# On-chip table lookups of a DLRM tower: one fp32 product in place of two fp32r products

## The chip, the cores and the metric

The kernel runs on one core of a Trainium2 chip. The metric is the device time of one execution in microseconds. Times here are medians of several executions; the rows come from one profiled execution of the kernel.

## What is computed

For 512 samples the reference looks up one row of 128 numbers in each of 26 tables, forms all pairwise dot products of the 27 vectors (26 rows and the dense features), and feeds the dense features, the 351 products and the dense features again into three layers.

```python
e = jnp.stack([tbl_0[ids[:, 0]], ..., tbl_25[ids[:, 25]]], axis=1)      # 512 x 26 x 128
combined = jnp.concatenate([dense_features[:, None, :], sparse_features], axis=1)
interactions = jnp.einsum('bfd,bgd->bfg', combined, combined)
interactions_flat = interactions[:, iu, ju]                             # 351 pairs
z = jnp.concatenate([dense_features, interactions_flat], axis=1)
h = jnp.concatenate([z, r_dense_features], axis=1)
h = jnp.maximum(h @ W_top1 + b_top1, 0.0)                               # 607 x 512
h = jnp.maximum(h @ W_top2 + b_top2, 0.0)                               # 512 x 256
y = h @ W_top3                                                          # 256 x 1
```

## The kernel before

The samples go in four tiles of 128 (NT = 4). Every instruction of every engine stands in an order written out by hand; semaphores tie the engines together.

**Two ways to look up.** Nineteen of the 26 tables are read with an indirect DMA each per tile (L287, issued by POOL): 76 gathers in all, one after the other, 19 for each of the four tiles. The rows of two tiles fit into the tile `rows`, so POOL waits with tile 2 until PE has turned all of tile 0 (`x_turned`), and with tile 3 until tile 1 is turned. The other seven tables (K = 7, those with 1000 rows) are loaded whole (L214, issued by SP, 500 KB each) as 125 partitions of 8 rows, and the rows of all 512 samples are taken from them on the chip by products with a matrix of zeros and ones. Four tables have a place in `table` at a time (TB = 4).

**One on-chip lookup i.** PE spreads the ids of the table over 125 partitions (L306, fp16), ACT copies them to SBUF (`widen`, L639). For each of the eight rows c of a partition the ids are compared with the number of the row, which gives `hot`, 125 x 512 ones and zeros: DVE does six or seven of the eight (L530, `by_vector`), ACT the rest in two steps (L623 `distance`, L627 `hot`). The table goes to the products in two parts: `table_hi`, the table rounded to fp32r by a cast of ACT (L620), and `table_lo`, the rest that DVE subtracts (L533), in fp32r too. PE then sums eight products of 512 columns with `table_hi` (L320) and eight with `table_lo` (L324) into one bank of PSUM, and `small_summed` counts the lookup. ACT copies the bank out (`copy_small`, L635). `hot`, `table_hi` and `table_lo` are double-buffered (q = i % 2): marking for lookup i waits for `small_summed` of lookup i - 2.

**What SP loads, in order:** the ids, tables 0 and 1, dense features, tables 2 and 3, two 128 x 512 parts of W_top1, then tables 4, 5 and 6, each once `hi_ready` and `lo_ready` say that its place is free, then the rest of W_top1 in 26 pieces (`w_pairs`, L244), W_top2, the biases and W_top3 (`weights_loaded`), then dense features of tiles 2 and 3.

**Order on PE.** `spread_ids`, then for i = 0 to 6 `look_up(i)`, with the gathered rows of tile 0 turned in groups in between (`turn_group`, L339, transposes of 128 x 128: one group of four behind each of lookups 1 to 4, the last two groups, four rows together, behind lookup 5). Then per tile t: `interact(t)`, 64 fp32 products of two samples each (L366) in eight shares over three banks, which DVE (L551) and ACT (L664) empty into `gram`; then `finish_tile(t)`, which picks the pairs out of `gram` (L393), turns them (L400), computes the layers (L381, L406, L415, and L423 one tile later) and turns the groups of the next tile in between (L339). In tile 0 DVE and ACT begin to empty the banks when all weights have landed (`weights_loaded`); from the fourth share on, PE waits for an emptied bank.

Of the kernel before, what the change touches and what calls it, by code (L numbers as in the profile page):

```python
# [4 lines left out]

F32 = mybir.dt.float32
F32R = mybir.dt.float32r
F16 = mybir.dt.float16
I32 = mybir.dt.int32
ALU = mybir.AluOpType  # L10
# [5 lines left out]
def dlrm_tower(nc, dense, ids, tables, W_top1, b_top1, W_top2, b_top2, W_top3, out):  # L16
# [11 lines left out]
    B, D = dense.shape  # L28
# [7 lines left out]
    TB = 4  # L36
# [8 lines left out]
    TC = 8  # L45
# [3 lines left out]
    TR = tables[small[0]].shape[0] // TC  # L49
# [30 lines left out]
    def pair_start(f):  # L80
        return f * (F - 1) - f * (f - 1) // 2
# [15 lines left out]
    with ExitStack() as ctx:  # L97
        def sb(name, shape, dt=F32):
            return ctx.enter_context(nc.sbuf_tensor(name, shape, dt))
# [4 lines left out]
        def sem(name):  # L104
            return ctx.enter_context(nc.semaphore(name))
# [9 lines left out]
        pick = sb("pick", [P, K, TR], F16)  # L115
        ids_wide = sb("ids_wide", [TR, K * B])
        table = sb("table", [TR, TB, TC * D])
        table_hi = sb("table_hi", [TR, 2, TC * D], F32R)
        table_lo = sb("table_lo", [TR, 2, TC * D], F32R)
        distance = sb("distance", [TR, 2, B])  # L120
        hot = sb("hot", [TR, 2, TC, B], F32R)
        small_rows = sb("small_rows", [D, K * B])
        rows = sb("rows", [P, 2, F, D])
        xt = sb("xt", [D, P, S])
# [23 lines left out]
        small_bank = [g_bank[2 - (K - 1 - i) % 2] for i in range(K)]  # L148
# [24 lines left out]
        ids_wide_ready = sem("ids_wide_ready")  # L173
        table_loaded = [sem(f"table_loaded{n}") for n in range(TB)]
        act_warm = sem("act_warm")
        hi_ready = sem("hi_ready")
        lo_ready = sem("lo_ready")
        distance_ready = sem("distance_ready")
        hot_ready_v = sem("hot_ready_v")
        hot_ready_s = sem("hot_ready_s")  # L180
        small_summed = sem("small_summed")
# [29 lines left out]
        @block.sync  # L211
        def _(sp):
            def load_table(i):
                sp.dma_start(table[:, i % TB, :], tables[small[i]].rearrange("(p c) d -> p (c d)", c=TC),  # L214
                             ).then_inc(table_loaded[i % TB], 16)

            def load_dense(t):
                sp.dma_start(rows[:, t % 2, F - 1, :], dense.rearrange("(p t) d -> t p d", p=P)[t],
                             ).then_inc(dense_loaded[t % 2], 16)


            by_tile = ids.rearrange("(p t) f -> p t f", p=P)
            sp.dma_start(ids_sb[:, 0, :], by_tile[:, 0, :]).then_inc(ids_loaded, 16)
            sp.dma_start(ids_sb[:, 1:NT, :], by_tile[:, 1:NT, :]).then_inc(all_ids_loaded, 16)
            load_table(0)
            load_table(1)
            load_dense(0)
            load_dense(1)
            for i in range(2, TB):
                load_table(i)  # L230
            sp.dma_start(w1_first[:], W_top1[0:D, :]).then_inc(w1_loaded, 16)
            sp.dma_start(w1_last[:], W_top1[D + PAIRS:D + PAIRS + D, :]).then_inc(w1_loaded, 16)
            for i in range(TB, K):

                sp.wait_ge(hi_ready, i - TB + 1)
                sp.wait_ge(lo_ready, i - TB + 1)
                load_table(i)
            for k in range(ZC):

                for a, b, at in chunks[k]:  # L240
                    for f in (a, b):
                        n = F - 1 - f
                        first = D + pair_start(f)
                        sp.dma_start(w1_pairs[at:at + n, k, :], W_top1[first:first + n, :],  # L244
                                     ).then_inc(weights_loaded, 16)
                        at += n
            sp.dma_start(w2[:], W_top2.rearrange("(c p) n -> p c n", c=C1)).then_inc(weights_loaded, 16)
            with nc.allow_non_contiguous_dma(reason="columns of a few hundred words, once"):
                sp.dma_start(b1[:], b_top1.rearrange("(c p) -> p c", c=C1)).then_inc(weights_loaded, 16)
                sp.dma_start(b2[:], b_top2.rearrange("(c p) -> p c", c=C2)).then_inc(weights_loaded, 16)  # L250
                sp.dma_start(w3[:], W_top3.rearrange("(c p) o -> p (c o)", c=C2)).then_inc(weights_loaded, 16)
            for t in range(2, NT):

                sp.wait_ge(x_turned, NX * (t - 1))
                load_dense(t)
            sp.wait_ge(y_ready, NT)
            sp.dma_start(out.rearrange("n o -> o n"), y[:].rearrange("o p t -> o (p t)")).then_inc(y_stored, 16)
            sp.wait_ge(y_stored, 16)
# [34 lines left out]
        def _(pe):  # L293
# [14 lines left out]

            def look_up(i, q):

                pe.wait_ge(hi_ready, i + 1)
                if i >= 2:

                    pe.wait_ge(small_copied, i - 1)
                for c in range(TC):
                    if c < by_vector[i]:
                        pe.wait_ge(hot_ready_v, sum(by_vector[:i]) + c + 1)
                    else:
                        pe.wait_ge(hot_ready_s, TC * i - sum(by_vector[:i + 1]) + c + 1)
                    pe.matmul(small_bank[i][:, 0:B], table_hi[:, q, c * D:c * D + D], hot[:, q, c, :],  # L320
                              start=(c == 0), stop=False)
                pe.wait_ge(lo_ready, i + 1)
                for c in range(TC):
                    mm = pe.matmul(small_bank[i][:, 0:B], table_lo[:, q, c * D:c * D + D], hot[:, q, c, :],  # L324
                                   start=False, stop=(c == TC - 1))
                mm.then_inc(small_summed, 1)

            def turn_group(p, i, g):
# [179 lines left out]
        def _(dve):  # L508
# [11 lines left out]
            dve.wait_ge(ids_t_cleared, 1)  # L520
            nc.vector.tensor_copy(ids_t[0:K, :], x_bank[0][0:K, 0:B]).then_inc(ids_t_ready, 1)

            def split_and_mark(i, q):

                if i >= 2:

                    dve.wait_ge(small_summed, i - 1)
                dve.wait_ge(ids_wide_ready, i + 1)
                for c in range(by_vector[i]):
                    nc.vector.tensor_scalar(hot[:, q, c, :], ids_wide[:, bass.ts(i, B)], row_of[:, c:c + 1], None,  # L530
                                            ALU.is_equal).then_inc(hot_ready_v, 1)
                dve.wait_ge(hi_ready, i + 1)
                nc.vector.tensor_tensor(table_lo[:, q, :], table[:, i % TB, :], table_hi[:, q, :].bitcast(F32),  # L533
                                        ALU.subtract).then_inc(lo_ready, 1)

            def place(t, g):
                dve.wait_ge(x_turned, NX * t + g + 1)
                copy_group(nc.vector.tensor_copy, g).then_inc(x_ready[0], 1)
# [45 lines left out]
                nc.vector.tensor_copy(y[:, :, t], y_out(t)).then_inc(y_ready, 1)  # L584

            for i in range(K):
                split_and_mark(i, i % 2)
                for g in first_groups[i - 1] if i else []:
                    if g % 2 == 0:
                        place(0, g)  # L590
# [20 lines left out]

        @block.scalar
        def _(act):
            def split_and_mark(i, q):

                act.wait_ge(table_loaded[i % TB], 16 * (i // TB) + 16)
                if i >= 2:

                    act.wait_ge(small_summed, i - 1)
                nc.scalar.copy(table_hi[:, q, :], table[:, i % TB, :]).then_inc(hi_ready, 1)  # L620
                act.wait_ge(ids_wide_ready, i + 1)
                for c in range(by_vector[i], TC):
                    nc.scalar.activation(distance[:, c % 2, :], ids_wide[:, bass.ts(i, B)], ACT.Abs,  # L623
                                         bias=row_of[:, c:c + 1], scale=-1.0).then_inc(distance_ready, 1)
                for c in range(by_vector[i], TC):
                    act.wait_ge(distance_ready, TC * i - sum(by_vector[:i + 1]) + c + 1)
                    nc.scalar.activation(hot[:, q, c, :], distance[:, c % 2, :], ACT.Relu, bias=1.0,  # L627
                                         scale=-1.0).then_inc(hot_ready_s, 1)
# [59 lines left out]
            for i in range(K + 1):  # L688
                if i < K:
                    widen(i)  # L690
                    split_and_mark(i, i % 2)
                if i == K:

                    for a in range(H):
                        n, m = F - 1 - a, F - 1 - (H + a)
                        op = nc.scalar.copy(orders[:, a, n + m:n + S], ident[0:S + M, m:S])
                    op.then_inc(orders_ready, 1)
                if i > 0:
                    copy_small(i - 1)
                    for g in first_groups[i - 1]:  # L700
                        if g % 2:
                            place(0, g)
# [27 lines left out]
```

## Time and profile before

| | us |
|---|---|
| median of 3 executions | 126.4 |
| lowest and highest | 126.05, 129.78 |
| the profiled execution | 126.9 |
| its span, first to last instruction | 125.0 |
| busy in the span: PE / DVE / ACT / POOL | 107.5 / 73.0 / 63.6 / 80.7 |

The span lies inside the profiled execution's time; 1.9 us are around it. PE is TensorE (PEld its weight loads, which overlap its matmuls), DVE VectorE, ACT ScalarE, POOL GpSimd, SP SyncE; SPq is SP's queue with the DMAs that it issues. Matmuls are pipelined, so the duration of one is longer than its distance from the next, and a busy PE isn't PE at its peak. L366 is line 366 of the kernel. The granted clock is a share of TensorE's 2.4 GHz.

### The profile page before, as it was taken

The numbers are of one execution on the slowest core, as the hardware profiler recorded it, in microseconds if no ns is written. First come the engines' busy times: TensorE is split into PE (matmuls) and PEld (weight loads), VectorE is DVE, ScalarE is ACT, GpSimd is POOL, SyncE is SP. The second block draws the span as 40 slices with busy tenths as digits, with TensorE's granted clock in tenths as the row PEclk, the third lists the DMA queues.
The fourth block names the chain that finished last, engine by engine and source line by source line (L and its number), as shares of the span: only waits on it lengthen the run. The fifth ranks groups of instructions, "written<-read, shape, count | busy, mean of one in ns | idle before, by whom it ended". The sixth has DMA issues, their size and how long they took to land.

```text
span 125.0 us, 2598 instructions
## 1 busy us (share of the span) xinstructions
PE 107.5 (86%) x987; PEld 92.3 (74%) x987; DVE 73.0 (58%) x226; ACT 63.6 (51%) x174; POOL 80.7 (65%) x87
## 2 busy tenths in 40 slices
PE   0479999987858698589999999999999968899993
PEld 0227766755645466589999899999899868798991
DVE  6469539955973599374854457553377613454222
ACT  4045587595829694153835346645358331355221
POOL 6878788888877877777787878787878783000000
PEclk9999999999999999977999999999999999999999
DMA  1468644444444774212121312121212121000000
GB/s 26 147 164 200 186 152 152 157 163 168 154 149 146 196 188 100 73 46 64 42 63 47 84 42 68 45 63 47 63 42 67 43 63 42 0 5 0 0 5 1
DMA packets 6665, 10.82 MB, mean 87 GB/s; under 512 B 2930, under 2 KB 3954, under 8 KB 6653
## 3 DMA queue, kind: packets, MB, share of 16 engines
q0 software_dynamic: 2432, 4.99, 15.9%
q1 hardware_dynamic: 4221, 5.67, 14.8%
q8 instruction: 8, 0.13, 0.4%
q14 instruction: 4, 0.03, 0.1%
HBM read 10.65 MB, written 0.00 MB: 85 GB/s over the span
## 4 chain that ended last, share of the span: by engine, by line
POOL 62%; issue 19%; PE 14%; DMA 2%; POOLq 1%; ACT 0%; DVE 0%
POOL rows L287 61%; PE g_bank L366 6%; PE h_bank L406 2%; DMA rows<-in_tbl,ids_sb 2%; PE h_bank L415 1%; PE z_bank L415 1%; POOLq L97 1%; PE g_bank L393 1%; PE h_bank L381 1%; POOL gram L276 1%; PE x_bank L339 1%; PE g_bank L423 0%; PE z_bank L393 0%; PE h_bank L423 0%; ACT xt L492 0%
## 5 line engine op out<-in xcount | busy, mean ns | idle before, releaser
L287 POOL DMA_INDIRECT rows<-in_tbl,ids_sb x76 | 78.8, 1036 | 23.0 <-issue 23.0
L366 PE MATMUL g_bank<-xt 128*58 128x52 f32 x512 | 30.3, 222 | 3.1 <-DVE gram L551 2.0
L366 PEld LDWEIGHTS g_bank<-xt 128*58 128x58 f32 x512 | 29.4, 139 | 4.5 <-issue 2.1
L551 DVE COPY gram<-g_bank 26x117 f32<-26x117 f32 (+1 forms) x64 | 16.9, 263 | 16.1 <-PE g_bank L366 13.1
L530 DVE TENSOR_SCALAR hot<-ids_wide,row_of 125x512 fp32r<-125x512 f32 x46 | 19.1, 484 | 9.2 <-ACT ids_wide L639 9.2
L320 PE MATMUL g_bank<-hot,table_hi 125*128 125x512 f32 x56 | 18.0, 450 | 5.8 <-ACT table_hi L620 5.4
L664 ACT COPY gram<-g_bank 26x117 f32<-26x117 f32 (+2 forms) x64 | 15.0, 234 | 15.6 <-PE g_bank L366 15.0
L320 PEld LDWEIGHTS g_bank<-hot,table_hi 125*128 125x128 f32 x56 | 11.0, 207 | 12.1 <-ACT table_hi L620 7.6
L492 DVE COPY xt<-x_bank 128x128 f32<-128x128 f32 (+3 forms) x20 | 11.9, 656 | 6.3 <-PE x_bank L339 6.2
L492 ACT COPY xt<-x_bank 128x256 f32<-128x256 f32 (+2 forms) x16 | 10.1, 686 | 9.8 <-PE x_bank L339 9.8
L324 PE MATMUL g_bank<-hot,table_lo 125*128 125x512 f32 x56 | 14.5, 402 | 0.0
L339 PE MATMUL x_bank<-ident,rows 128*128 128x128 f32 x80 | 12.3, 276 | 1.7 <-DMA rows<-in_tbl,ids_sb 1.7
L620 ACT CAST table_hi<-table 125x1024 fp32r<-125x1024 f32 x7 | 7.3, 1047 | 11.5 <-DMA table<-in_tbl 11.5
L324 PEld LDWEIGHTS g_bank<-hot,table_lo 125*128 125x128 f32 x56 | 10.7, 194 | 2.9 <-DVE table_lo L533 0.6
L406 PE MATMUL h_bank<-zt,w_pairs 120*128 120x128 f32 (+1 forms) x96 | 12.0, 276 | 0.0
L339 PEld LDWEIGHTS x_bank<-ident,rows 128*128 128x128 f32 x80 | 9.3, 141 | 2.9 <-DMA rows<-in_tbl,ids_sb 2.0
L406 PEld LDWEIGHTS h_bank<-zt,w_pairs 120*128 120x128 f32 (+1 forms) x96 | 11.3, 192 | 0.1
L533 DVE TENSOR_TENSOR table_lo<-table,table_hi 125x1024 fp32r<-125x1024 f32 x7 | 8.5, 1218 | 2.2 <-ACT table_hi L620 2.2
L623 ACT ACTIVATE distance<-ids_wide,row_of 125x512 f32<-125x512 f32 x10 | 6.9, 716 | 0.0
L575 DVE TENSOR_SCALAR h<-h_bank,b 128x128 f32<-128x128 f32 x8 | 2.4, 346 | 7.5 <-PE h_bank L406 7.5
L627 ACT ACTIVATE hot<-distance 125x512 fp32r<-125x512 f32 x10 | 5.9, 621 | 0.1
L393 PE MATMUL g_bank<-orders,gram 58*128 58x58 f32 (+8 forms) x36 | 5.4, 277 | 0.1
(67 smaller groups left out, 95.6 us busy)
## 6 DMA issues: line engine op xcount, KB each, us to landing
table<-in_tbl SPq DMA_DIRECT2D x7, 500.0 KB
rows<-in_tbl,ids_sb POOLq DMA_INDIRECT x76, 2.9
w<-in_W_top SPq DMA_DIRECT2D x1, 512.0 KB
rows<-in_r_dense_features SPq DMA_DIRECT2D x4, 64.0 KB, 7.0
w_first<-in_W_top SPq DMA_DIRECT2D x1, 256.0 KB, 8.4
w_last<-in_W_top SPq DMA_DIRECT2D x1, 256.0 KB, 16.1
w_pairs<-in_W_top SPq DMA_DIRECT2D x1, 52.0 KB
w_pairs<-in_W_top SPq DMA_DIRECT2D x1, 50.0 KB
```

The source lines that it names most:

```text
L287: pool.indirect_dma_start(rows[:, t % 2, r, :], None, tables[T - 1 - r], bass.IndirectOffsetOnAxis(ids_sb[:, t, T - 1 - r:T - r], 0),).the ...
L320: pe.matmul(small_bank[i][:, 0:B], table_hi[:, q, c * D:c * D + D], hot[:, q, c, :], start=(c == 0), stop=False)
L324: mm = pe.matmul(small_bank[i][:, 0:B], table_lo[:, q, c * D:c * D + D], hot[:, q, c, :], start=False, stop=(c == TC - 1))
L339: mm = pe.transpose(x_bank[g % 2][:, k * P:k * P + P], rows[:, p, r, :], ident[:])
L366: mm = pe.matmul(g_bank[g % 3][0:S + M, k * M:(k + 2) * M], two.rearrange("d s r -> d (s r)")[:, 0:S + M], two[:, :, 1:F], start=True, sto ...
L406: mm = pe.matmul(h1_out(c), w1_pairs[0:n, k, c * P:c * P + P], zt[0:n, k, :], start=False, stop=(k == ZC - 1), skip_group_check=True)
L492: op = eng_copy(xt[:, :, r:r + n].rearrange("d s r -> d r s"), x_bank[g % 2][:, k * P:(k + n) * P].rearrange("d (r s) -> d r s", r=n),)
L530: nc.vector.tensor_scalar(hot[:, q, c, :], ids_wide[:, bass.ts(i, B)], row_of[:, c:c + 1], None, ALU.is_equal).then_inc(hot_ready_v, 1)
L533: nc.vector.tensor_tensor(table_lo[:, q, :], table[:, i % TB, :], table_hi[:, q, :].bitcast(F32), ALU.subtract).then_inc(lo_ready, 1)
L551: op = nc.vector.tensor_copy(there, here)
L620: nc.scalar.copy(table_hi[:, q, :], table[:, i % TB, :]).then_inc(hi_ready, 1)
L664: op = nc.scalar.copy(there, here)
```

## The change

The tiles `table_hi` and `table_lo` go, with the cast and the subtraction that filled them and the semaphores `hi_ready` and `lo_ready`. `hot` is fp32. A lookup is eight fp32 products with `table` as it was loaded. PE itself waits for the table's DMA, and SP loads a table into a place again when the lookup that read it is summed.

```diff
-        table_hi = sb("table_hi", [TR, 2, TC * D], F32R)
-        table_lo = sb("table_lo", [TR, 2, TC * D], F32R)
-        hot = sb("hot", [TR, 2, TC, B], F32R)
+        hot = sb("hot", [TR, 2, TC, B])
...
             for i in range(TB, K):
-                sp.wait_ge(hi_ready, i - TB + 1)
-                sp.wait_ge(lo_ready, i - TB + 1)
+                sp.wait_ge(small_summed, i - TB + 1)
                 load_table(i)
...
             def look_up(i, q):
-                pe.wait_ge(hi_ready, i + 1)
+                pe.wait_ge(table_loaded[i % TB], 16 * (i // TB) + 16)
...
-                    pe.matmul(small_bank[i][:, 0:B], table_hi[:, q, c * D:c * D + D], hot[:, q, c, :],
-                              start=(c == 0), stop=False)
-                pe.wait_ge(lo_ready, i + 1)
-                for c in range(TC):
-                    mm = pe.matmul(small_bank[i][:, 0:B], table_lo[:, q, c * D:c * D + D], hot[:, q, c, :],
-                                   start=False, stop=(c == TC - 1))
+                    mm = pe.matmul(small_bank[i][:, 0:B], table[:, i % TB, c * D:c * D + D], hot[:, q, c, :],
+                                   start=(c == 0), stop=(c == TC - 1))
                 mm.then_inc(small_summed, 1)
...
-            def split_and_mark(i, q):
+            def mark(i, q):
...
-                dve.wait_ge(hi_ready, i + 1)
-                nc.vector.tensor_tensor(table_lo[:, q, :], table[:, i % TB, :], table_hi[:, q, :].bitcast(F32),
-                                        ALU.subtract).then_inc(lo_ready, 1)
...
-            def split_and_mark(i, q):
-                act.wait_ge(table_loaded[i % TB], 16 * (i // TB) + 16)
+            def mark(i, q):
...
-                nc.scalar.copy(table_hi[:, q, :], table[:, i % TB, :]).then_inc(hi_ready, 1)
```

The order on PE from the last spread ids to the turning of tile 0's first group, that is lookups 0 and 1, before:

```order
L306 MATMUL h_bank<-ids_t,pick 125x512 x2
L320 MATMUL g_bank<-hot,table_hi 128x512 [waits hot_ready_v,hi_ready]
L320 MATMUL g_bank<-hot,table_hi 128x512 [waits hot_ready_v] x6
L320 MATMUL g_bank<-hot,table_hi 128x512 [waits hot_ready_s]
L324 MATMUL g_bank<-hot,table_lo 128x512 [waits lo_ready]
L324 MATMUL g_bank<-hot,table_lo 128x512 x7
L320 MATMUL g_bank<-hot,table_hi 128x512 [waits hot_ready_v,hi_ready]
L320 MATMUL g_bank<-hot,table_hi 128x512 [waits hot_ready_v] x5
L320 MATMUL g_bank<-hot,table_hi 128x512 [waits hot_ready_s] x2
L324 MATMUL g_bank<-hot,table_lo 128x512 [waits lo_ready]
L324 MATMUL g_bank<-hot,table_lo 128x512 x7
L339 MATMUL x_bank<-ident,rows 128x128 [waits dense_loaded0,gathered0_0,ids_wide_ready]
```

The same place on PE after the change (`hot_ready_v` and `hot_ready_s` are the marks of DVE and of ACT):

```order
L300 MATMUL h_bank<-ids_t,pick 125x512 x2
L314 MATMUL g_bank<-hot,table 128x512 [waits hot_ready_v,table_loaded0]
L314 MATMUL g_bank<-hot,table 128x512 [waits hot_ready_v] x6
L314 MATMUL g_bank<-hot,table 128x512 [waits hot_ready_s]
L314 MATMUL g_bank<-hot,table 128x512 [waits hot_ready_v,table_loaded1]
L314 MATMUL g_bank<-hot,table 128x512 [waits hot_ready_v] x5
L314 MATMUL g_bank<-hot,table 128x512 [waits hot_ready_s] x2
L329 MATMUL x_bank<-ident,rows 128x128 [waits dense_loaded0,gathered0_0,ids_wide_ready]
```

Sixteen products of a lookup have become eight, and the wait for ACT's cast has become one for the DMA.

The order on SP's queue around the reloaded tables and the first weights, before:

```order
L231 DMA w_first<-in_W_top 128x512
L232 DMA w_last<-in_W_top 128x512
L214 DMA table<-in_tbl 125x1024 [waits lo_ready,hi_ready] x3
L244 DMA w_pairs<-in_W_top 26x512
L244 DMA w_pairs<-in_W_top 13x512
```

The same place on SP after the change:

```order
L226 DMA w_first<-in_W_top 128x512
L227 DMA w_last<-in_W_top 128x512
L209 DMA table<-in_tbl 125x1024 [waits small_summed] x3
L238 DMA w_pairs<-in_W_top 26x512
L238 DMA w_pairs<-in_W_top 13x512
```

The order on SP is the same; the three tables, and the weights queued behind them, now wait for the ends of lookups 0, 1 and 2.

## Rows read from the trace of the kernel before

**Rows 1.** The chain of waits: start us, us, what

```profile
102.27 2.54 DMA rows<-in_tbl,ids_sb
```

**Rows 2.** The timeline of PE from 48 us: start, us, engine, line, operation, count [idle before]

```profile
47.77 0.40 PE L324 MATMUL g_bank<-hot,table_lo 125*128 125x512 f32 x1
48.73 3.05 PE L366 MATMUL g_bank<-xt 128*58 128x52 f32 x54 [0.55 <-ACT xt L634]
53.75 5.74 PE L366 MATMUL g_bank<-xt 128*58 128x52 f32 x74 [1.97 <-DVE gram L551]
59.42 1.09 PE L339 MATMUL x_bank<-ident,rows 128*128 128x128 f32 x8
...
69.25 2.12 PE L366 MATMUL g_bank<-xt 128*58 128x52 f32 x36
...
86.71 2.12 PE L366 MATMUL g_bank<-xt 128*58 128x52 f32 x36
...
106.95 7.00 PE L366 MATMUL g_bank<-xt 128*58 128x52 f32 x128 [0.55 <-ACT xt L492]
```

**Rows 3.** Busy time by stretch: each engine (instructions), granted clock, DMA share, GB/s

```profile
9.00:11.50 2.50, 1.94 (x5) 1.55 (x6) 2.50 (x6) 2.23 (x4) 1.89 (x3) 1.00 0.69 152
...
52.00:59.40 7.40, 5.65 (x74) 5.61 (x74) 4.17 (x15) 3.27 (x13) 5.67 (x6) 0.77 0.22 57
```

**Rows 4.** PE over the lookups, timeline, and L320's durations (min/median/max) before 13 us

```profile
9.56 3.78 PE L320 MATMUL g_bank<-hot,table_hi 125*128 125x512 f32 x8 [0.87 <-ACT table_hi L620]
...
20.51 2.12 PE L320 MATMUL g_bank<-hot,table_hi 125*128 125x512 f32 x8 [0.28 <-ACT table_hi L620]
...
24.43 0.60 PE L339 MATMUL x_bank<-ident,rows 128*128 128x128 f32 x4
...
27.84 2.00 PE L324 MATMUL g_bank<-hot,table_lo 125*128 125x512 f32 x8
29.68 0.38 PE L306 MATMUL z_bank<-ids_t,pick 128*125 128x512 f16 x1
...
L320 PE MATMUL g_bank<-hot,table_hi x8: 628/628/797, 9.6 to 12.7; 125*128 125x512 f32 x8
```

**Rows 5.** ACT and DVE over the lookups, timeline

```profile
7.27 3.05 DVE L530 TENSOR_SCALAR hot<-ids_wide,row_of 125x512 fp32r<-125x512 f32 x7 [1.46 <-ACT ids_wide L639]
...
8.46 1.04 ACT L620 CAST table_hi<-table 125x1024 fp32r<-125x1024 f32 x1 [1.22 <-DMA table<-in_tbl]
...
27.35 0.56 ACT L635 COPY small_rows<-g_bank 128x512 f32<-128x512 f32 x1
...
28.69 0.64 ACT L639 COPY ids_wide<-h_bank 125x512 f32<-125x512 f32 x1
...
42.91 1.04 ACT L620 CAST table_hi<-table 125x1024 fp32r<-125x1024 f32 x1 [1.07 <-DMA table<-in_tbl]
```

**Rows 6.** SP's queue, and DVE where it waits for the weights, timeline

```profile
11.54 11.21 SPq L214 DMA_DIRECT2D table<-in_tbl  x3
...
22.80 18.52 SPq L244 DMA_DIRECT2D w_pairs<-in_W_top  x26
...
52.57 1.12 DVE L551 COPY gram<-g_bank 26x117 f32<-26x117 f32 x4 [2.02 <-DMA w<-in_W_top]
```

**Rows 7.** PE's smaller fp32 products in the last stages and tile 0, timeline

```profile
65.15 1.95 PE L406 MATMUL h_bank<-zt,w_pairs 120*128 120x128 f32 x16
66.94 0.49 PE L339 MATMUL x_bank<-ident,rows 128*128 128x128 f32 x3
...
122.00 0.60 PE L423 MATMUL g_bank<-h,w 128*1 128x128 f32 x4
122.43 0.60 PE L423 MATMUL h_bank<-h,w 128*1 128x128 f32 x4
```

**Rows 8.** POOL's first gathers for tiles 2 and 3, timeline

```profile
57.12 0.94 POOL L287 DMA_INDIRECT rows<-in_tbl,ids_sb  x1 [0.30 <-issue]
...
81.00 0.95 POOL L287 DMA_INDIRECT rows<-in_tbl,ids_sb  x1 [0.30 <-issue]
```

More of the change, by code:

```diff
@@ L6 @@
 F32 = mybir.dt.float32
-F32R = mybir.dt.float32r
 F16 = mybir.dt.float16
@@ L175, in dlrm_tower @@
         act_warm = sem("act_warm")
-        hi_ready = sem("hi_ready")
-        lo_ready = sem("lo_ready")
         distance_ready = sem("distance_ready")
@@ L586, in _ @@
             for i in range(K):
-                split_and_mark(i, i % 2)
+                mark(i, i % 2)
                 for g in first_groups[i - 1] if i else []:
@@ L690, in _ @@
                     widen(i)
-                    split_and_mark(i, i % 2)
+                    mark(i, i % 2)
                 if i == K:
```

## The prediction

> **What bounds the kernel now.** I read the chain of waits first. It runs along POOL's gathers (L287) to 102.27, waits 2.54 us for the last one to land, and then follows PE through the last tile [rows 1]. So the gathers set the end. The next question is how far behind them PE is, because the change touches PE. The timeline of PE from 48 us on answers it [rows 2]. The products of pairs of samples (L366) start at 48.73 for tile 0, at 69.25 for tile 1 and at 86.71 for tile 2, so a tile takes 17.46 us. From 59.42 until the gathers of tile 3, near 100, PE never stands still. Without the gathers, tile 3 would start at 86.71 + 17.46 = 104.17, plus the wait of 0.55 for ACT's copy that stands at its row: 104.7 [rows 2]. It starts at 106.95. **PE has 2.2 us of slack behind the gathers, no more.** PE also loses time inside tile 0. Its first 54 records take 3.05 us, then it stands until 53.75 (DVE and ACT could not empty the banks before the weights had landed at 52.57, rows 6), and then 74 take 5.74 us at a granted clock of 0.77 between 52 and 59.4, where all 128 of tile 3 take 7.00 [rows 2, 3, 6].
>
> The last question is what sets 48.73. There the timeline of PE and ACT over the lookups [rows 4, 5] shows seven lookups, each with 8 products with table_hi (L320) and 8 with table_lo (L324). The 16 records of lookup 2 occupy PE for 3.92 us (20.51 to 24.43), while the seven lookups spread from 9.56 to 48.17, 5.5 us each: PE waits for the cast (L620), and the cast waits for the table's DMA, for table 6 until 42.91. Before the change the lookups are bound by the table loads, and PE has room between them.
>
> **The price of one product.** An fp32r record with 512 columns follows the next at (24.43 - 20.51)/16 = 0.245 us, and at (29.68 - 27.84)/8 = 0.230 us in the back-to-back half of lookup 3 [rows 4]. The trace shows no fp32 product with 512 columns, so I bound it by smaller ones. An fp32 product is two records: 64 pairs of samples per tile stand as 128 (54 + 74) records of L366 [rows 2]. The 16 records of L406 with 128 columns take (66.94 - 65.15)/16 = 0.112 us each. The four of L423 have a stationary operand of one column, so no weight load can set their pace, and still take (122.43 - 122.00)/4 = 0.108 us [rows 7]. At 2.4 GHz, 128 columns at one per cycle would be 0.053, so an fp32 record passes a column in two cycles, an fp32r record in one (512/2.4 = 0.213 against 0.230). Upper bound, the 128-column record four times: 2 x 4 x 0.112 = 0.89 us a product. Lower bound, the slope between L366 (52 columns, 7.00/128 = 0.055) and L423 (128 columns, 0.108) [rows 2, 7]: 0.108 + 384 x 0.0007 = 0.38, times 2 = 0.76; L366 loads 58 columns for the 52 that it moves, so its pace may be that of the load, and I give this end little weight. I take the row nearest to it, L406: two cycles a column and the 0.005 that a record has there over its 0.107: 2 x (0.427 + 0.005) = 0.864, rounded to 0.87. The far bound below is an fp32 record no dearer than an fp32r one, 2 x 0.23 = 0.46; it is a rival.
>
> The Trainium skill (FP8 and Floating Point Precision, section TensorE Precision Notes) counts true fp32 as four passes through the array. By that rule the product would be an estimated 4 x 512/2.4 GHz = 0.853 us, and the sum below 1 us smaller.
>
> **The change part by part.** (a) PE: 112 fp32r products out, 56 fp32 ones (112 records) in. A lookup goes from 16 x 0.245 = 3.9 us to 8 x 0.87 = 6.96.
> (b) ACT's cast (1.04 us each) and DVE's subtraction go. The cast stood between table and product: table 0 was there at 8.46, lookup 0 started at 9.56. From now on PE is the later one, so this is worth something only there: a start at 8.5 [rows 4, 5].
> (c) The marks (L530, L623, L627) stay. DVE makes 7 in 3.05 us [rows 5]. They may start some 2.3 us after the lookup two ahead ends (on ACT the copy of the result, a placed group and the widened ids, 27.35 to 29.33), so they are ready 5.4 us after it, inside the 7.0 us of the lookup that runs then. Cost nothing. If a product took the lower bound, 6.1 us, it would still hold.
> (d) SP's wait for tables 4 to 6 goes from the subtraction to the end of the lookup. Table 4 is issued at about 17.6 instead of 11.54, table 6 and behind it the weights at about 32 instead of 22.8. Before, table 6, issued just ahead of 22.80, was there at 42.91, some 20.4 us later. With the same lag tables 4 and 6 land at 38.0 and 52.4, and lookups 4 and 6 start at 40.0 and 54.8 by the sum below. So hidden, by 2 us at worst. The weights: 52.57 - 22.80 = 29.8 us after the first of them is issued, so at 61.8 at the latest, where they are wanted 3.05 us into tile 0's products, at 65.5 [rows 2, 5, 6]. Hidden too, and the stall of tile 0 goes.
> (e) POOL starts tile 2's gathers at 57.12, the 39th row, and tile 3's at 81.00, the 58th [rows 8]. They need tile 0 turned (now at about 54.8, behind lookup 5) and tile 1 (before 69.25, by the sum below at 79.3). Both come before; POOL isn't moved.
>
> **The sum.** Lookup 0 starts at 8.5. The granted clock stands as 1.00 there [rows 3], but the rows are those of the lower level, 1.2 GHz: the eight records of L320 last 628 ns and up, the last from 12.7 on, where later ones last 400 [rows 2, 4]. I take 12.9 for the change of level. From 8.5 to 12.9 it does half work: 4.4 us is 2.6 products at 1.70, the other 5.4 take 4.7 us, end at 17.6. Lookups 1 to 6: 6 x 6.96 = 41.8. In between 20 turned rows at 0.11 and one spread product: 2.4. That is 61.8, and 0.7 us more for the last record, ACT's copy and the start (48.73 - 47.77 less the 0.23 of the last record, rows 2): tile 0 starts at 62.5, **13.8 us later**. Its products then take the 7.0 us of tile 3 instead of 10.7 (48.73 to 59.42): **3.7 us back**. So they end 10.1 us later than at 59.42 [rows 2]. Tiles 1 and 2 follow at 17.46 each. Tile 3 starts at 104.7 + 10.1 = 114.8, the 2.2 us of slack being used up, against 106.95: **+7.9 us**, and the rest is the same 18 us. Span 125.0 + 7.9 = 132.9. The profiled execution took 126.9 us, 1.9 outside the span, and lies 0.5 above the median of 126.4. So 134.8 by its own measure, 134.3 by the median's.
>
> **Rivals.** (A) *An fp32 record costs what an fp32r record costs.* The lookups would stay bound by the tables: table 6 at 42.9, 3.75 us of products, tile 0 at about 47.4, a stall for the weights as before, and the gathers set the end at 125.0: 126.4, not slower. For it: the operand reads are the same four bytes. Against it: L423 [rows 7], twice the time per column. It decides from a product under about 0.6 us on, where the tables stay the later ones.
> (B) *The weight loads no longer hide* behind the records before them. The price from rows: a record of L406, its load of 128 columns included, takes 0.112 us, so a bare load costs at most that, and 112 of them 12.5: 146.8. Against it: the fp32r record of 512 columns has the same load and takes 0.230 where its columns alone take 0.213, so there the load is hidden [rows 4, 7]. The Trainium skill (TensorE: Matmul & The Clock Gate, section The mechanism, in the part on packing) has weight loads overlap running matmuls only when their row groups differ, and these use the same rows; with its 128/1.2 GHz = 0.107 us a load, an estimated 12.0 us would come on top.
> (C) *Weights or tables late.* SP's queue is held till 32 us; if the 26 transfers land more than 3.7 us beyond my bound, tile 0 stalls again, with the low clock behind it: up to +3.7, 138.0.
> (D) *PE on the lower level for longer* in the unbroken run of products: until 15.5 instead of 12.9 +1.3, for all of lookup 0 +4.5, 138.8; or raised as early as 9.9, -1.5, 132.8. Before, PE stood idle for 0.87 us ahead of lookup 0 [rows 4]; now it doesn't, which speaks for early.
>
> **How the numbers follow.** My forecast 0.83, with its own range of 131.1 to 136.7: a price of 0.84 to 0.89 gives -1.7 to +1.1, the clock -1.5 to +1.3. A 0.05, B 0.03, C 0.05, D beyond that 0.04. The range 131.0 to 138.0 takes in C and most of D and leaves out A, B and the far lower bound of the price. Two per cent (2.5 us) is about what a measurement of this kernel can tell from no change. Slower holds all but A and a price near 0.76, which would be 56 x 0.11 = 6.2 us less, 128.1: faster 0.02, same 0.07, slower 0.91.
>
> **What would show it.** Right: about 0.43 us between L314 records, a lookup every 7 to 7.4 us, no wait for a table behind lookup 0; tile 0's products near 62.5, in one piece of 7 us; POOL's 39th gather still at 57; the chain of waits on PE instead of POOL. Wrong: records every 0.23 (A) or 0.54 (B), DVE waiting for w at L538 in tile 0 (C), 0.85 between records after 13 us (D), or POOL idle ahead of a gather.

## The result, and the profile after

The changed kernel takes 133.31 us (median of 10 executions, 132.48 to 134.71); the kernel before in the same session has a lowest time of 125.79 and a median of 128.7. The ratio of the two is 1.056, 95% interval 1.051 to 1.062, so it is slower by 5 to 6%. The ratio leaves out the executions that lie more than 1.5% above the fastest of their kernel, of which the kernel before has more (up to 130.77 us), and is therefore larger than the quotient of the two medians. The profiled execution took 133.39 us with a span of 131.6; by the measure of the profile the forecast was 134.8 and 132.9, by the median's 134.3.

From the page of the changed kernel: its busy time, its chain of waits by engine, and the row of the new products (columns as in part 5 of the page: operation, shapes, count, busy us, mean ns of one, idle time before). The last line is the chain of waits of the kernel before.

```profile
PE 122.8 (93%) x987; PEld 90.2 (69%) x987; DVE 64.6 (49%) x219; ACT 57.6 (44%) x167; POOL 79.3 (60%) x87
...
PE 93%; DMA 2%; DVE 1%; issue 1%; ACT 1%; SPq 0%; DVEq 0%
...
L314 PE MATMUL g_bank<-hot,table 125*128 125x512 f32 x112 | 49.8, 599 | 0.0
...
POOL 62%; issue 19%; PE 14%; DMA 2%; POOLq 1%; ACT 0%; DVE 0%
```

The count of PE's instructions is still 987: 112 fp32r products went, and 56 fp32 products came that are two records each. But POOL, 62% of the chain before, has left it, and PE is 93% of it, with no idle time ahead of any of the 112 records.

The timeline of PE, to be laid beside [rows 2, 4]:

```profile
9.22 14.63 PE L314 MATMUL g_bank<-hot,table 125*128 125x512 f32 x32
23.69 0.60 PE L329 MATMUL x_bank<-ident,rows 128*128 128x128 f32 x4
24.13 7.03 PE L314 MATMUL g_bank<-hot,table 125*128 125x512 f32 x16
31.00 0.60 PE L329 MATMUL x_bank<-ident,rows 128*128 128x128 f32 x4
...
61.16 7.00 PE L356 MATMUL g_bank<-xt 128*58 128x52 f32 x128 [0.56 <-ACT xt L619]
68.09 1.09 PE L329 MATMUL x_bank<-ident,rows 128*128 128x128 f32 x8
...
77.93 2.12 PE L356 MATMUL g_bank<-xt 128*58 128x52 f32 x36
...
95.38 2.12 PE L356 MATMUL g_bank<-xt 128*58 128x52 f32 x36
...
113.53 7.00 PE L356 MATMUL g_bank<-xt 128*58 128x52 f32 x128 [0.55 <-ACT xt L482]
```

A lookup is (31.00 - 24.13)/16 = 0.4294 us a record and 6.87 us in all. Tile 0's products run in one piece of 7.00 us from 61.16, where they took 10.7 us from 48.73 before. From there to the gathers of tile 3 each row stands at the distance that it had before: 17.45 us a tile. Tile 3, which now waits for no gather, starts at 113.53 against 106.95, and the span grows by the same 6.6 us.

The engines beside PE, timeline rows of SP and of POOL's first gathers for tiles 2 and 3 (the 39th and the 58th of its rows), against [rows 6, 8]:

```profile
17.02 14.43 SPq L209 DMA_DIRECT2D table<-in_tbl  x3
31.49 9.95 SPq L238 DMA_DIRECT2D w_pairs<-in_W_top  x26
...
55.81 0.95 POOL L281 DMA_INDIRECT rows<-in_tbl,ids_sb  x1 [0.30 <-issue]
...
79.67 0.94 POOL L281 DMA_INDIRECT rows<-in_tbl,ids_sb  x1 [0.30 <-issue]
```

SP waits for the ends of lookups 0 to 2 and issues the first weights 8.7 us later than before. POOL is not held up; it is 1.3 us earlier than before, to its last gather, which starts at 102.18 and started at 103.52 before. Its gathers of the first 50 us are a little shorter. The profiles divide here. In the four of kernels that have the subtraction of `table_lo` and all gathers (the kernel before, `no_stall`, `sp_wait_alone`, `fill_stall`), the last gather starts at 103.2 to 105.0. In the five of kernels without the subtraction in which POOL never waits for PE (the changed kernel, `seven_products`, `halves`, `warm_start`, `hi_only`), it starts at 100.4 to 102.2. That the subtraction is the cause is not shown. The shift gives the changed kernel nothing, as the gathers no longer set its end.

### The profile page after: what moved, and what is told of

It reads as the page before. It is cut to its first block, busy times and chain, and to the rows that moved or that the text cites. A ratio compares the mean times of both kernels' runs of the same rounds, so it can differ in the third digit from the quotient of the medians.

```text
span 131.6 us, 2581 instructions
## 1 busy us (share of the span) xinstructions
PE 122.8 (93%) x987; PEld 90.2 (69%) x987; DVE 64.6 (49%) x219; ACT 57.6 (44%) x167; POOL 79.3 (60%) x87
## 4 chain that ended last, share of the span: by engine, by line
PE 93%; DMA 2%; DVE 1%; issue 1%; ACT 1%; SPq 0%; DVEq 0%
PE g_bank L314 37%; PE g_bank L356 21%; PE h_bank L396 8%; PE x_bank L329 7%; PE g_bank L383 4%; PE h_bank L371 3%; PE h_bank L405 3%; PE z_bank L405 3%; DMA ids_sb<-in_ids 2%; PE z_bank L383 1%; PE h_bank L413 1%; PE g_bank L390 1%; PE x_bank L300 1%; PE x_bank L293 1%; PE z_bank L390 1%
## 5 line engine op out<-in xcount | busy, mean ns | idle before, releaser
L281 POOL DMA_INDIRECT rows<-in_tbl,ids_sb x76 | 77.4, 1018 | 23.0 <-issue 23.0
L314 PE MATMUL g_bank<-hot,table 125*128 125x512 f32 x112 | 49.8, 599 | 0.0
L314 PEld LDWEIGHTS g_bank<-hot,table 125*128 125x128 f32 x112 | 21.3, 194 | 24.7 <-issue 21.9
L356 PEld LDWEIGHTS g_bank<-xt 128*58 128x58 f32 x512 | 27.7, 133 | 2.8 <-issue 2.6
L356 PE MATMUL g_bank<-xt 128*58 128x52 f32 x512 | 28.5, 216 | 1.1 <-ACT xt L619 0.6
L520 DVE TENSOR_SCALAR hot<-ids_wide,row_of 125x512 f32<-125x512 f32 x46 | 18.8, 481 | 17.6 <-ACT ids_wide L624 17.6
L649 ACT COPY gram<-g_bank 26x117 f32<-26x117 f32 (+2 forms) x64 | 15.0, 234 | 15.3 <-PE g_bank L356 14.8
L620 ACT COPY small_rows<-g_bank 128x512 f32<-128x512 f32 x7 | 4.1, 591 | 24.5 <-PE g_bank L314 24.5
L612 ACT ACTIVATE hot<-distance 125x512 f32<-125x512 f32 x10 | 5.9, 620 | 0.1
L383 PEld LDWEIGHTS g_bank<-orders,gram 58*128 58x128 f32 (+8 forms) x36 | 4.8, 209 | 0.8 <-issue 0.5
L405 PE MATMUL h_bank<-h,w 128*128 128x128 f32 x32 | 5.0, 280 | 0.0
```

Of the source, the lines that this page charges most:

```text
L281: pool.indirect_dma_start(rows[:, t % 2, r, :], None, tables[T - 1 - r], bass.IndirectOffsetOnAxis(ids_sb[:, t, T - 1 - r:T - r], 0),).the ...
L314: mm = pe.matmul(small_bank[i][:, 0:B], table[:, i % TB, c * D:c * D + D], hot[:, q, c, :], start=(c == 0), stop=(c == TC - 1))
L356: mm = pe.matmul(g_bank[g % 3][0:S + M, k * M:(k + 2) * M], two.rearrange("d s r -> d (s r)")[:, 0:S + M], two[:, :, 1:F], start=True, sto ...
L383: mm = pe.transpose(z_out[k][:, at:at + n + S], gram[0:S + n, :, H - 1 - a], orders[0:S + n, a, 0:S + n])
L405: mm = pe.matmul(h2_out[c], w2[:, k, c * P:c * P + P], h1[:, k, :], start=(k == 0), stop=(k == C1 - 1))
L649: op = nc.scalar.copy(there, here)
```

## The experiments

My theory was: PE's records decide everything between the first lookup and tile 3 in the changed kernel, at 0.43 us a record, and the gathers decide the kernel before with PE some 2 us behind. The rivals were the later reloads of SP, the weight loads of PE, and the number of products rather than their type.

**One product of eight less, and one more.**

```diff
+                    if c == 1:
+                        continue
                     mm = pe.matmul(small_bank[i][:, 0:B], table[:, i % TB, c * D:c * D + D], hot[:, q, c, :], ...)
```

> The changed kernel with the product for row c = 1 of every lookup left out (its sums are not those of the reference), so 49 fp32 products instead of 56. My theory (PE sets the end, one product is 0.859 us by the trace of the changed kernel): 7 x 0.859 = 6.0 us less, so some 127.4 us, and PE is then only about 1 us behind the gathers. Rival (SP's later reloads or the marks set the pace of the lookups): well under 6 us less, with waits for a table or for hot at L314. Lookups should start about 6.4 us apart.

```diff
+                    for again in range(2 if c == 1 else 1):
                         mm = pe.matmul(small_bank[i][:, 0:B], table[:, i % TB, c * D:c * D + D], hot[:, q, c, :], ...)
```

> The changed kernel with the product for row c = 1 of every lookup done twice (the sums differ), 63 products. My theory: 7 x 0.859 = 6.0 us more, 139.4 us, no hidden part. Rival (some of PE's time is slack behind a load or the gathers): less than 6 us.

Measured: 127.16 us (126.98 to 128.0) and 139.18 us (138.89 to 139.53), 6.2 us less and 5.9 us more than the changed kernel for seven products each. The expected 6.0 us came on both sides within 0.2; the rivals had less. The two profiles show what else moves. With seven products, tile 3 starts at 106.98, by coincidence within 0.03 us of its place in the kernel before: PE waits for no gather (only the usual ACT copy stands at the row), and the last gather starts at 101.9:

```profile
104.93 0.49 PE L331 MATMUL x_bank<-ident,rows 128*128 128x128 f32 x3
...
106.98 5.19 PE L358 MATMUL g_bank<-xt 128*58 128x52 f32 x94 [0.55 <-ACT xt L484]
```

With nine, tile 0 is turned so late that POOL waits 5 us for it, and it still costs nothing:

```profile
59.26 1.43 POOL L281 DMA_INDIRECT rows<-in_tbl,ids_sb  x1 [4.99 <-PE x_bank L330]
```

**Twice the weight loads.** Each product in two halves of 256 columns. (The sums are not those of the reference. The likely reason, which no run shows, is that the second half of row c = 0 opens the sum of the whole bank anew. PE does the work of a correct form.)

```diff
+                    for half in range(2):
+                        cols = slice(half * B // 2, half * B // 2 + B // 2)
+                        mm = pe.matmul(small_bank[i][:, cols], table[:, i % TB, c * D:c * D + D],
+                                       hot[:, q, c, cols], start=(c == 0), stop=(c == TC - 1), skip_group_check=True)
```

> The changed kernel with each product of 512 columns cut into two of 256: the same columns, twice the weight loads (224 records of L314, each with a load of 128 columns). If loads hide behind the records before them: a record takes 0.213 + 0.003 to 0.005, a product of 512 some 0.01 us more, +0.5 us in all. If a load's cost shows: 112 more loads at up to 0.11 us, +12 us.

Measured: 133.91 us (133.55 to 134.55), +0.6. In the timeline of PE a record of 256 columns follows the next at (53.10 - 46.20)/32 = 0.2156 us, half of 0.4294 to within a nanosecond, though it now carries a load of 128 columns:

```profile
46.20 7.07 PE L316 MATMUL g_bank<-hot,table 125*128 125x256 f32 x32
53.10 0.60 PE L332 MATMUL x_bank<-ident,rows 128*128 128x128 f32 x4
```

The loads are hidden; what PE pays is two cycles of 2.4 GHz per column and record (0.4294 us for 512 columns is 2.01).

**fp32r, without the rest.** The kernel before with `table_lo`, its products and the subtraction taken out:

```diff
-                for c in range(TC):
-                    mm = pe.matmul(small_bank[i][:, 0:B], table_lo[:, q, c * D:c * D + D], hot[:, q, c, :],
-                                   start=False, stop=(c == TC - 1))
```

> The kernel before with the eight products of table_lo and the subtraction left out: one fp32r product per row of a partition instead of one fp32 product (the rest of the table is not added). My theory: a record at 0.23 us, a lookup 1.9 us on PE, lookups paced by the table loads (5.5 to 6 us apart), the end set by the gathers: 126.4 us as the kernel before, same. Rival (the count of products, not their type, is what PE pays): as slow as the changed kernel, 133.

Measured: 126.03 us, ratio to the kernel before 0.994, interval 0.982 to 1.006: the same. So eight products a lookup are not the price, eight fp32 products are. PE waits 12.5 us for the cast in place of 5.4 and then 4.3 us for the weights, since tile 0 starts sooner (47.54) and the weights don't. The number came as expected, but not the reason. In the profiled execution (127.07 us; the ten go from 124.12 to 127.77) the last gather starts at 100.4 and PE waits for none. PE itself sets the end: behind the stall it runs at the lower clock, 74 records in 6.97 us, and tile 3 starts at 107.22:

```profile
PE g_bank L319 <- ACT table_hi L612: 12.5, 7, 2.3
PE g_bank L361 <- DVE gram L543: 4.3, 1, 4.3
...
54.88 6.97 PE L361 MATMUL g_bank<-xt 128*58 128x52 f32 x74 [4.29 <-DVE gram L543]
...
107.22 7.00 PE L361 MATMUL g_bank<-xt 128*58 128x52 f32 x128 [0.55 <-ACT xt L487]
```

**Fewer gathers, before and after.** The last 12 gathers of tile 3 (groups 2 to 5) are left out of both kernels:

```diff
-                        if r < T:
+                        if r < T and not (t == NT - 1 and g >= 2):
...
-                pe.wait_ge(gathered[p][g], 16 * n * i + 16 * n)
+                pe.wait_ge(gathered[p][g], 16 * n * (0 if t == NT - 1 and g >= 2 else i) + 16 * n)
```

> The kernel before without the 12 gathers of tile 3's groups 2 to 5 (those 12 rows of the last tile stay the ones of tile 1). POOL is done 15 us earlier. My theory (the gathers set the end of the kernel before, with PE 2.2 us behind): 2.2 us less than the kernel before, and PE the end of the chain, so some 124.2 us. Rival (PE has more room than that): more than 3 us less.

> The same 12 gathers left out of the changed kernel. My theory (PE alone sets its end, the gathers are hidden): no change, 133.3 us within 0.3. Rival (gathers still hold it in part): faster by up to 2 us.

Measured: 124.04 us (ratio to the kernel before 0.976, interval 0.969 to 0.984) and 133.2 us (132.83 to 133.83). This pair shows the change of bound directly: the same 15 us of POOL's work are worth 2 to 3.9 us by the interval, 3.0 by the profiles (span 122.0 for 125.0), to the one kernel and nothing to the other. The 3.0 us of the profiles have two parts. In the profile of `before_few` the clock doesn't fall behind tile 0's stall, so tile 2 starts 0.95 us sooner (85.76 for 86.71). From tile 2 to tile 3 it takes 18.15 us, where the kernel before takes 20.24. Only these 2.1 us are what the gathers held PE back:

```profile
54.32 4.21 PE L366 MATMUL g_bank<-xt 128*58 128x52 f32 x74 [2.46 <-DVE gram L551]
...
85.76 2.12 PE L366 MATMUL g_bank<-xt 128*58 128x52 f32 x36
...
103.91 7.00 PE L366 MATMUL g_bank<-xt 128*58 128x52 f32 x128 [0.55 <-ACT xt L492]
```

**Tile 0's wait for the weights.** DVE and ACT wait for the weights after tile 0's last share instead of before its first, alone and with fewer gathers:

```diff
-            dve.wait_ge(weights_loaded, 16 * (M + 4))
             dve.wait_ge(gram_cleared, 2)
             for t in range(NT):
                 keep_products(t)
+                if t == 0:
+                    dve.wait_ge(weights_loaded, 16 * (M + 4))
                 finish_tile(t)
```

> The kernel before, where DVE and ACT empty the banks of tile 0 without waiting for the weights (they wait for them after the last share of tile 0). PE's tile 0 should run in one piece of 7 us at the full granted clock and tile 0's products end 3.7 us earlier. My theory (the gathers set the end): the lowest times stay at 126, none of the 3.7 us shows; if the spread of the kernel before up to 131 comes from stretches at the lower clock that exceed PE's 2.2 us of slack, the median falls towards 126. Rival (the stall was part of the end): 122.5 us.

> The two edits together, in the kernel before: no wait for the weights in tile 0, and the 12 gathers of tile 3 left out (those rows of the last tile stay the ones of tile 1). My theory: now both 2.2 us and 3.7 us come out, 120.5 us. Rival (the stall's 3.7 us are not on PE's path to the end): 124, as with fewer gathers alone.

Measured alone: 128.16 us (127.69 to 129.47), ratio 1.011, interval 1.003 to 1.018. Nothing is gained, as expected, but the rest of the expectation failed: the lowest time is 127.69, not 126 (126.36 for the kernel before in the same session), and the median does not fall to 126. Its profile (128.28 us) shows why for that execution. Busy time by stretch (span of the stretch, busy us and records of each engine, granted clock, DMA share, GB/s), and PE's timeline in tile 3:

```profile
60.00:95.00 35.00, 34.76 (x429) 32.80 (x427) 19.73 (x64) 17.50 (x60) 26.47 (x29) 1.00 0.22 57
...
101.00:105.00 4.00, 4.00 (x20) 4.00 (x20) 0.61 (x2) 1.03 (x2) 2.54 (x3) 0.50 0.25 61
```

```profile
48.52 7.00 PE L366 MATMUL g_bank<-xt 128*58 128x52 f32 x128 [0.55 <-ACT xt L635]
...
100.81 1.12 PE L339 MATMUL x_bank<-ident,rows 128*128 128x128 f32 x4 [3.43 <-DMA rows<-in_tbl,ids_sb]
101.72 3.62 PE L406 MATMUL h_bank<-zt,w_pairs 120*128 120x128 f32 x16
...
108.37 3.80 PE L366 MATMUL g_bank<-xt 128*58 128x52 f32 x68 [0.55 <-ACT xt L492]
```

Tile 0 runs in one piece, PE arrives at tile 3's gathers earlier, stands for 3.43 us, and goes on at half the clock: the 16 records of L406 take 3.62 us where they took 1.95 [rows 7]. This lies on the chain to the end, and tile 3 starts at 108.37 instead of 106.95. With fewer gathers as well: 121.79 us (121.16 to 122.94), 2.25 us under `before_few` where I expected 3.7. In the profile of `before_few` tile 0 has the stall (2.46 us) without the fall of the clock behind it (74 records in 4.21 us, 5.74 in [rows 2]), so there was nothing more than the stall to take away.

**The part of the change on SP's queue.** Alone in the kernel before, and its opposite in the changed kernel:

```diff
-                sp.wait_ge(hi_ready, i - TB + 1)
-                sp.wait_ge(lo_ready, i - TB + 1)
+                sp.wait_ge(small_summed, i - TB + 1)
```

> The kernel before with one part of the change: SP reloads a table after small_summed instead of after hi_ready and lo_ready. Tables 4 and 6 are issued some 4 and 2 us later, the weights too. My theory: the lookups keep their pace, tile 0's stall grows from 2.0 to about 4 us and takes up PE's 2.2 us of slack: between 0 and 1 us more than the kernel before. Rival (the later reloads are a real part of the changed kernel's 7 us): 2 us more or above, and lookups 4 to 6 start later.

```diff
-    TB = 4
+    TB = 7
```

> The changed kernel with seven places in table (TB = 7), so that no reload waits and the weights follow at once. My theory (SP's waits are hidden behind PE): no change, 133.3 us within 0.4. Rival: 1 us faster or more.

Measured: 129.11 us, ratio 1.011, interval 0.999 to 1.024, and 133.43 us (132.04 to 135.62) against 133.31. The first interval is too wide to settle 2 us. Its timeline shows the lookups: lookup 4 starts at 31.84 (31.81 before), lookup 6 at 43.01 (44.01 before), so they are not later for the later reloads. The stall in tile 0 was expected to grow to some 4 us and is 2.35, with the second piece at 53.83 (53.75 before). What makes this execution of 129.64 us long is a gather that PE waits for until 102.40 (101.08 before), and the lower clock behind it:

```profile
31.84 2.12 PE L319 MATMUL g_bank<-hot,table_hi 125*128 125x512 f32 x8 [1.21 <-ACT table_hi L619]
...
43.01 2.35 PE L319 MATMUL g_bank<-hot,table_hi 125*128 125x512 f32 x8 [0.52 <-DVE hot L529]
...
53.83 5.74 PE L365 MATMUL g_bank<-xt 128*58 128x52 f32 x74 [2.35 <-DVE gram L550]
...
102.40 0.81 PE L338 MATMUL x_bank<-ident,rows 128*128 128x128 f32 x4 [2.54 <-DMA rows<-in_tbl,ids_sb]
```

For the changed kernel the rival falls: no record of L314 waits for a table there, and `all_resident`, with no wait on SP, has nearly the same median and the same 7.3 us from lookup to lookup.

**Work in the stall, and work before the start.** Ten fp32r products (into a bank that nothing reads) where the kernel before stands in tile 0, and five fp32 products of `ident` with itself ahead of the ids in the changed kernel:

```diff
+                    if t == 0 and g == 3:
+                        for n in range(10):
+                            pe.matmul(z_bank[:, 0:B], table_hi[:, 0, 0:D], hot[:, 0, 0, :], start=True, stop=True)
```

> The kernel before with ten extra fp32r products (2.3 us, into a bank that nothing reads) where PE stands in tile 0 until the weights have landed. My theory (the spread of the kernel before from 126 to 131 us comes from stretches in which the clock falls after that stall and PE then passes the gathers): granted clock 1.00 in tile 0 and a median near 126, 1 to 2 us under the kernel before in the same runs. Rival (the spread comes from POOL's gathers or the DMAs): same median as the kernel before.

```diff
                 pe.wait_ge(consts_ready, 4)
+                for n in range(5):
+                    pe.matmul(z_bank[:, 0:P], ident[:], ident[:], start=True, stop=True)
                 pe.wait_ge(ids_float, 1)
```

> The changed kernel with five extra fp32 products of ident with itself before the ids are ready, while PE has nothing else to do. My theory (PE alone sets the end from its first record on, and the lower clock level costs what it still has of it): the level rises some 2 us earlier, the records of the ids and of lookup 0 at the lower level get fewer, 0.7 to 1.5 us less than the changed kernel. Rival (the level does not depend on these records): no change; or the extra records delay the ids: up to 0.5 us more.

Measured for the first: 128.22 us (126.43 to 131.16), ratio 0.995, interval 0.986 to 1.003: inconclusive. In the profiled execution, which took 130.71 us, the clock is 1.00 in tile 0, but PE then waits 3.41 us for a gather and runs at 0.50 from 102 to 107:

```profile
102.59 1.12 PE L339 MATMUL x_bank<-ident,rows 128*128 128x128 f32 x4 [3.41 <-DMA rows<-in_tbl,ids_sb]
103.50 3.62 PE L409 MATMUL h_bank<-zt,w_pairs 120*128 120x128 f32 x16
```

The tile that starts at 106.95 in the kernel before starts at 110.24 here. Of these 3.3 us, 1.5 are the gather, which comes later (102.59 for 101.08), and 1.8 the lower clock behind the wait. So in this execution the rival, that the gathers make the spread, has a part as well.

Measured for the second: 133.48 us (133.1 to 133.97) against 133.31, no change. The expected 0.7 to 1.5 us didn't come, and the rival (the level doesn't depend on these records) fits the profile: the 32 records of lookups 0 and 1 take (23.32 - 8.73) = 14.59 us, where the changed kernel's take 14.47.

```profile
1.99 2.50 PE L292 MATMUL z_bank<-ident 128*128 128x128 f32 x10 [1.99 <-POOL row_of L266]
...
8.73 14.75 PE L316 MATMUL g_bank<-hot,table 125*128 125x512 f32 x32
23.32 0.60 PE L331 MATMUL x_bank<-ident,rows 128*128 128x128 f32 x4
```

## Where the prediction held and where it missed, step by step

*The bound before.* Right: PE stands 2.1 us behind the gathers by `before_few` (20.24 less 18.15 us from tile 2 to tile 3), for which the prediction had 2.2. One row was misread on the way: the 2.54 us at the end of the gathers belong to the 75th gather, which PE's group of three at 104.85 waits for, and not to the last. No number hung on it.

*The price of a product.* 0.87 us forecast, 2 x 0.4294 = 0.859 measured, between the bounds of 0.76 and 0.89, and halfway between two cycles a column with the 0.005 (0.864) and without it (0.853). It overstates the sum by 56 x 0.011 = 0.6 us. The estimate by the four passes of the Trainium skill (FP8 and Floating Point Precision, section TensorE Precision Notes) was 0.853, and the trace agrees with it within 0.006 us. `seven_products` and `nine_products` give 0.88 and 0.84 us a product from the times alone.

*The lower clock level in lookup 0.* This is the term that was mis-sized. Forecast: until 12.9 us, 2.2 us lost. Measured: 32 records take 14.47 us where they would take 32 x 0.4294 = 13.74 at the upper level, so 0.73 us were lost and the level rose at about 10.7. That is 1.5 us too much in the sum, on the early side that rival D named.

*The start.* 8.5 forecast, 9.22 measured: in this execution DVE waits 0.7 us for the ids, and PE's first transposes start at 4.83 for 4.09. In `all_resident` and `halves` they start at 4.1. Together 62.5 + 0.7 - 1.5 - 0.6 = 61.1, and tile 0 starts at 61.16.

*The 3.7 us back in tile 0.* Right: 48.73 to 59.42 was 10.7 us, 61.16 to 68.09 is 6.9.

*What was to be hidden.* SP, the marks and POOL: right, no record of L314 waited. The later weights as well: DVE empties tile 0's first bank when PE has filled it, and waits for no weight:

```profile
62.43 1.12 DVE L538 COPY gram<-g_bank 26x117 f32<-26x117 f32 x4 [4.38 <-PE g_bank L356]
```

That POOL isn't moved was not quite so: its gathers for tiles 2 and 3 start 1.3 us earlier.

*The slack.* Tile 3 starts 6.6 us later; with tile 0 ending 68.09 - 59.42 = 8.7 us later, 2.1 us were absorbed, for 2.2 forecast. The total is 1.4 us under the forecast by the profile, all of it from the clock, the price and the start, and 1.0 us by the medians. The start and the level depend on the execution, so part of the small distance is luck.

*The rivals.* A falls with 0.4294 us a record. B falls with `halves`. The Trainium skill (TensorE: Matmul & The Clock Gate, section The mechanism) has loads overlap with running matmuls only when the row groups differ, and in the same section lets a load into the background weight buffer be pulled ahead as well. Here 224 loads of 128 columns on the same rows, one every 0.2156 us, added 0.6 us. So the measurement decides against the first for this stream; whether it is the second that hides the loads, no run here shows. C did not happen.

## What to carry to other kernels

Before replacing a split product by a plain fp32 one, price the columns: two fp32r products of N columns cost a little over 2N cycles of PE here (0.245 us each for 512), one fp32 product 4N (0.859 us). The instructions saved and the freed time of ACT and DVE brought nothing, because PE became the bound. Ask which engine is second in line, and by how much; here 2.1 us of slack and 3.7 us of a stall that vanished hid 5.8 of the 12.4 us by which tile 0 was late. And an earlier arrival of PE at a wait that stays may not be free: in the profile of `no_stall` it went with the lower clock in the stretch that sets the end.

## What the runs showed of the hardware that was not expected

The moment at which TensorE goes from 1.2 to 2.4 GHz at the start differs between executions of nearly the same program: lookup 0's first records already have the short duration at 9.75 us in `fill_stall`, the kernel before rises at about 12.9, the changed kernel at 10.7. In `all_resident` the 32 records take (25.92 - 9.59) = 16.33 us, 2.6 us more than at the upper level, so it rose near 14.8. The two rows of `fill_stall` and of `all_resident`, timelines of PE:

```profile
9.75 2.14 PE L320 MATMUL g_bank<-hot,table_hi 125*128 125x512 f32 x8 [1.06 <-ACT table_hi L623]
```

```profile
9.59 16.49 PE L314 MATMUL g_bank<-hot,table 125*128 125x512 f32 x32 [0.91 <-DMA table<-in_tbl]
25.92 0.60 PE L329 MATMUL x_bank<-ident,rows 128*128 128x128 f32 x4
```

In a kernel that is bound by PE from here on, that is up to 2.6 us. Each figure is from one execution, and in `all_resident` PE also waits 0.91 us for the first table, so how much of it the edits make is not shown.

The fall of the clock isn't told by the length of the idle time alone either. In tile 0 it fell after 1.97 us in the kernel before [rows 2, 3] and after 2.35 us in `sp_wait_alone`; after 2.46 us in `before_few` it did not. Ahead of tile 3 it fell after 2.5 us in `sp_wait_alone` and after 3.4 us in both profiles that had such a wait. The kernel before is open to this in two places, and its executions over all sessions scatter from 125.7 to 132.3 us. The changed kernel, whose PE never stands longer than 0.8 us after its first record, stays within 2.3 us. That the falls ahead of tile 3 make this scatter is argued from three profiles and from the range, not shown: no run filled the wait there. They can't be all of it, as the last gather too starts anywhere from 103.2 to 105.0 us in the four profiles that have the subtraction and all gathers.
